# Graph attention in a four-layer kernel: 16-bit rows of keys, the subtraction of the maxima on GpSimd, five buffers for shares and logits

## The edit

The rows of keys are held as bf16 in DRAM and in SBUF, in both stages. In the sum, the subtraction of the maxima is executed by GpSimd and not by VectorE. `owned` (an edge's own logit and maximum) has five buffers where it had one, the bent logits get five buffers of their own, and GpSimd's program goes through `in_turn`.

```diff
-    def shift_dve(dve, i, j):
+    def bend_dve(dve, i, j):
         g = SLOTS * i + j
-        owned, shifted = m["owned"][:, :], cut(m["shifted"][j][:, :], t=T)
-        of_edge = owned.rearrange("p (t q) -> p t q", t=T)
+        of_edge, bent = cut(m["owned"][j][:, :], t=T), cut(m["bent"][j][:, :], t=T)
         dve.wait_ge(s["owned"], ONE + g + 1)
-        dve.wait_ge(s["shifted"], ONE + g)
+        if not (isinstance(i, int) and i == 0):
+            dve.wait_ge(s["shifted"], ONE + g - SLOTS + 1)
         nc.vector.tensor_reduce(of_edge, own(j)...).then_inc(s["united"], 1)
...
-        nc.vector.tensor_tensor(shifted, of_edge[:, :, 0:HEADS], cut(m["x_rows"][j][:, :], t=T)[:, :, F:XA], ALU.add).then_inc(s["logits"], 1)
+        nc.vector.tensor_tensor(bent, of_edge[:, :, 0:HEADS], cut(m["x_rows"][j][:, :], t=T)[:, :, F:XA], ALU.add).then_inc(s["logits"], 1)
         dve.wait_ge(s["logits"], ONE + g + 1)
-        nc.vector.scalar_tensor_tensor(shifted, shifted, ATT_SLOPE, shifted, ALU.mult, ALU.max).then_inc(s["bent"], 1)
-        dve.wait_ge(s["bent"], ONE + g + 1)
-        nc.vector.tensor_tensor(shifted, shifted, of_edge[:, :, HEADS:U_L], ALU.subtract).then_inc(s["shifted"], 1)
+        nc.vector.scalar_tensor_tensor(bent, bent, ATT_SLOPE, bent, ALU.mult, ALU.max).then_inc(s["bent"], 1)
+
+    def shift_pool(pool, i, j):
+        g = SLOTS * i + j
+        pool.wait_ge(s["bent"], ONE + g + 1)
+        nc.gpsimd.tensor_tensor(cut(m["shifted"][j][:, :], t=T), cut(m["bent"][j][:, :], t=T),
+                                cut(m["owned"][j][:, :], t=T)[:, :, HEADS:U_L], ALU.subtract).then_inc(s["shifted"], 1)
...
         @block.gpsimd
         def _(pool):
-            with pool.Fori(0, PITERS) as i:
-                for j in range(SLOTS):
-                    weigh_pool(pool, i, j)
+            in_turn(pool, lambda i, j: shift_pool(pool, i, j), lambda i, j: weigh_pool(pool, i, j), iters=PITERS)
...
-        m["key_rows"] = nc.dram_tensor("key_rows", (PCOLS, P), F32, kind="Internal").ap()
+        m["key_rows"] = nc.dram_tensor("key_rows", (PCOLS, P), BF16, kind="Internal").ap()
...
-                sb("rows_turned", 32 * P, into=inner)
+                sb("rows_turned", 32 * P, BF16, into=inner)
...
# key_row of both stages: F32 -> BF16; owned: one buffer -> five; bent: five new buffers
```

More of the change, by code:

```diff
@@ L1462, in ahead_dve @@
         if isinstance(i, int) and SLOTS * i + j == 0:
-            shift_dve(dve, i, j)
+            bend_dve(dve, i, j)
     def behind_dve(dve, i, j):
@@ L1469, in behind_dve @@
         if not (isinstance(i, int) and SLOTS * i + j == PGROUPS - 1):
-            shift_dve(dve, i + (j + 1) // SLOTS, (j + 1) % SLOTS)
+            bend_dve(dve, i + (j + 1) // SLOTS, (j + 1) % SLOTS)
     def pe_own(pe, i, j):
@@ L2379, in build @@
             with ExitStack() as inner:
-                for name, cols, dt in (("rows", T * XA, F32), ("index2", 2 * T, I32), ("key_row", T * P, F32), ("x_turned", T * P, F32)):
+                for name, cols, dt in (("rows", T * XA, F32), ("index2", 2 * T, I32), ("key_row", T * P, BF16), ("x_turned", T * P, F32)):
                     m[name] = [inner.enter_context(nc.sbuf_tensor(f"{name}_{nc.next_id()}", [P, cols], dt)) for j in range(SLOTS)]
@@ L2392, in build @@
                 sb("slab_turned", SLAB * P, into=inner); sb("sb_w_in", F, into=inner); sb("sb_bias", F, into=inner)
-                sb("both", NB * U_L, into=inner); sb("u_l", NB * PIECES * U_L, BF16, into=inner); sb("owned", T * U_L, into=inner)
-                for name, cols, dt in (("rows", T * (HF + HEADS), F32), ("x_rows", T * XA, F32), ("key_row", T * P, F32), ("shifted", T * HEADS, F32),
+                sb("both", NB * U_L, into=inner); sb("u_l", NB * PIECES * U_L, BF16, into=inner)
+                for name, cols, dt in (("rows", T * (HF + HEADS), F32), ("x_rows", T * XA, F32), ("key_row", T * P, BF16), ("shifted", T * HEADS, F32), ("owned", T * U_L, F32), ("bent", T * HEADS, F32),
                                        ("onehot", T * P, F32), ("hot_turned", T * P, BF16), ("own_block", PIECES * U_L, BF16)):
```

## The program it belongs to

```python
def _L2_gnn_ref(h, edge_index, w, fc_w, fc_b, bias):
    hp = jnp.einsum('nf,hfo->hno', h, w)
    a_src = jnp.einsum('hnf,f->hn', hp, w_src)
    a_dst = jnp.einsum('hnf,f->hn', hp, w_dst)
    e = a_src[:, src] + a_dst[:, dst] + fc_b[0]
    e = jax.nn.leaky_relu(e, negative_slope=0.2)
    seg_max = jax.ops.segment_max(e.T, src, num_segments=n)
    e = jnp.exp(e - seg_max.T[:, src])
    seg_sum = jax.ops.segment_sum(e.T, src, num_segments=n)
    att = e / seg_sum.T[:, src]
    msg = att[:, :, None] * hp[:, dst, :]
    agg = jax.vmap(lambda m: jax.ops.segment_sum(m, src, num_segments=n))(msg)
    return agg.mean(axis=0) + bias
```

## Baseline

| | |
|---|---|
| median of 3 executions | 27771.33 us |
| the profiled execution: its time, its span | 27815.51 us, 27813.6 us |
| busy in the whole span: PE, PEld, DVE, ACT, POOL | 78%, 50%, 63%, 18%, 59% |
| the gather of the attention | from 13217 to about 18012 us |
| the sum of the attention, its 725 groups | from 18043 to 19777 us |

### One profiled run, no edit

How to read it: one execution, slowest core, us unless ns; L and a number is a source line. 1 busy time by engine, 2 the same in 40 slices (tenths; PEclk the granted TensorE clock), 3 DMA queues, 4 the chain that set the end, 5 groups by cost and what they waited for, 6 DMA issues and landing times. The chain is left out here.

```text
span 27813.6 us, 597359 instructions
## 1 busy us (share of the span) xinstructions
PE 21669.2 (78%) x151931; PEld 13805.6 (50%) x151932; DVE 17529.5 (63%) x44312; ACT 5038.7 (18%) x13490; POOL 16528.8 (59%) x16857
## 2 busy tenths in 40 slices
PE   8777777666666999935999999766477777777777
PEld 6444444222222999932677776566433333333333
DVE  9311112666666444412666666599688888888888
ACT  4111111111111111101111111122122222222222
POOL 0577776777777777775777777555244434333343
PEclk9655555555555555555655556699799999999999
DMA  2211111322222111102333333656333333333333
GB/s 66 39 31 31 31 31 36 52 50 50 51 51 47 36 35 35 36 15 13 80 78 78 79 79 79 66 176 176 109 91 90 90 89 89 88 89 89 89 88 84
DMA packets 2741968, 1883.53 MB, mean 68 GB/s; under 512 B 1726619, under 2 KB 2207129, under 8 KB 2739878
## 3 DMA queue, kind: packets, MB, share of 16 engines
q1 hardware_dynamic: 1990758, 1336.42, 19.5%
q0 software_dynamic: 516000, 217.22, 7.0%
q10 hardware_dynamic: 234400, 322.98, 4.7%
HBM read 1625.81 MB, written 243.62 MB: 67 GB/s over the span
## 5 line engine op out<-in xcount | busy, mean ns | idle before, releaser
L2173 POOL DMA_INDIRECT rows_x<-x_table,index x3125 | 3039.2, 973 | 4914.6 <-DMA index<-in_src 4152.0
L1378 POOL DMA_INDIRECT rows<-x_table,index x3625 | 3460.7, 955 | 1521.6 <-issue 1254.1
L178 PE MATMUL banks<-rows,onehot 128*128 128x33 f32 (+1 forms) x14440 | 3384.2, 411 | 994.4 <-DVE onehot L112 541.6
L578 POOL DMA_INDIRECT rows<-x_table,index x3125 | 2956.0, 946 | 1853.9 <-DMA index<-in_src 927.0
L178 PEld LDWEIGHTS banks<-rows,onehot 128*128 128x128 f32 x14440 | 3215.7, 330 | 1293.2 <-issue 1292.5
L728 POOL DMA_INDIRECT rows<-x_table,index x3125 | 3140.2, 1005 | 1020.6 <-issue 952.2
L867 POOL DMA_INDIRECT bucket_pairs<-pair,place_int x3125 | 3009.3, 963 | 1030.9 <-issue 951.1
L1288 DVE CUSTOM_DVE_ANT_0 junk<-banks,mask 128x320 f32<-128x320 f32 x5800 | 2551.0, 487 | 1580.5 <-PE banks L1323 1559.6
L154 DVE TENSOR_TENSOR acc<-acc,banks 128x33 f32 (+1 forms) x1444 | 298.3, 207 | 3271.5 <-PE banks L178 3271.5
L1865 DVE TENSOR_TENSOR first<-banks,h 128x768 f32<-128x768 f32 x2500 | 1940.8, 818 | 546.0 <-issue 369.2
L1323 PE MATMUL banks<-x_turned,vectors_wide 32*128 32x320 f32 x11600 | 2179.1, 723 | 0.0
(11 more groups left out here) (418 smaller groups left out, 36898.2 us busy)
## 6 DMA issues: line engine op xcount, KB each, us to landing
key_row<-key_rows SPq DMA_DIRECT2D x1450, 320.0 KB
h<-hidden_dram SPq DMA_DIRECT2D x10000, 40.0 KB
key_row<-dst_rows SPq DMA_DIRECT2D x625, 320.0 KB
rows<-x_table,index POOLq DMA_INDIRECT x9875
a_dram<-a ACTq DMA_DIRECT2D x625, 160.0 KB
a<-a_dram ACTq DMA_DIRECT2D x625, 160.0 KB
rows_dram<-rows ACTq DMA_DIRECT2D x725, 90.0 KB
x_rows<-rows_dram SPq DMA_DIRECT2D x725, 90.0 KB
```

Of the source, the lines that this page charges most:

```text
L178: mm = nc.tensor.matmul(m["ps"][7][:, 0:width], m["onehot"][j % 3][:, t * P:(t + 1) * P], rows[:, t, :], start=t == 0, stop=t == T - 1)
L578: nc.gpsimd.indirect_dma_start(out=m["rows"][j][:, t * W:t * W + F], out_offset=None, in_=m["x_table"], in_offset=bass.IndirectOffsetOnAxi ...
L1378: nc.gpsimd.indirect_dma_start(out=m["rows"][j][:, t * XA:t * XA + F], out_offset=None, in_=m["x_table"], in_offset=bass.IndirectOffsetOnA ...
L2173: nc.gpsimd.indirect_dma_start(out=m["rows_x"][j][:, t * F:(t + 1) * F], out_offset=None, in_=m["x_table"], in_offset=bass.IndirectOffsetO ...
```

## On the chip

The edit cost 7.8% of the run time.

The changed kernel takes 29947.81 us (median of 8 executions, 29923.08 to 29956.4) where the kernel before takes 27780.01 us (8 executions): a ratio of 1.0779, 95% interval 1.0767 to 1.0791. The change costs 2168 us.

The account below looks back on a forecast made before the run. The prediction took a ring through GpSimd, TensorE and VectorE to bound the sum: 5.3 us a group, 2.9 us more than before, 725 times, 2,110 us more. Likeliest 29,880 us in all, range 28,950 to 30,100.

Parts of the forecast that it names:

- The ring: In the sum, GpSimd's subtraction and multiplication, TensorE's product, VectorE's addition and logits follow one another within each group: 5.3 us.
- The subtraction and its handovers: In the sum, GpSimd's small subtraction with its handover was estimated at about 0.25 us a group.
- The handover to the product: In the sum, 0.15 us from GpSimd's multiplication until TensorE's product starts.
- The clock stays at 1.2 GHz: In the sum, TensorE, busy only some 55%, stays at the lower clock (0.50), giving 5.3 us a group.
- the ring at the higher clock: In the sum, with the fast product of 1.36 us: 4.1 us a group, 29,000 us in all.
- The two one-hot operations hide in the wait: In the sum, VectorE's two one-hot operations fit into its waiting time; no time of their own was added.
- The smaller rows of keys bring nothing to some tens of us: In both stages, smaller key rows save traffic, which sets neither stage's pace: nothing to some tens of us.
- The way to the other side: In the sum, if no ring closed, only VectorE's saving (about 130 us) remains: 27,640 us; chance of faster 0.04.

## Looking back

### Why the prediction was right in the main, and where it missed

The main cause of the outcome is the order of GpSimd's two operations. Subtracting for group g+1 ahead of multiplying for group g makes the multiplication wait for VectorE's logits of g+1, while VectorE adds the product of g before it forms the logits of g+2. So subtraction, multiplication, product, addition and logits follow one another once in every group: a ring. With only that wait put into the kernel before, nothing else changed, the kernel took 30,054 us; with the two operations in the other order and all else of the change kept, 27,836 us, against 29,948 us for the change and 27,771 us for the kernel before.

- **The ring, forecast at 5.3 us a group**: measured 5.38 (3898 us for 725 groups). Of its terms the multiplication (1.26 us), the product (2.54), the handover from product to addition (0.15, from the end of one to the start of the other) and the stretch from the addition to the bent logits (0.91) came as forecast. The subtraction and its handovers were put at 0.25 us and took 0.35; the subtraction alone took 0.23 us in the 143 groups where VectorE's one-hot didn't run beside it, and about 0.30 us in the others. The handover to the product was put at 0.15 us and took 0.15 or 0.33. These make up the small difference, 0.08 us a group, some 60 us in all.
- **The clock stays at 1.2 GHz**: right. The granted clock was 0.50 in the whole sum, TensorE busy for 49% of it (55% was forecast), with pauses of 2.6 to 2.9 us ahead of each product. With seven 128x128 matmuls a group that nobody reads put into the pause the clock was 1.00 and the kernel took 29,085 us. That is close to the 29,000 us that the forecast gave for the ring at the higher clock, so the two parts of the loss were also sized nearly right: about 1320 us for the ring, about 850 us for the clock. The Trainium skill, "TensorE: Matmul & The Clock Gate", section "HAM oscillation — how this bites in real kernels", tells of a loop in which each short burst of matmuls is followed by a longer wait for input, so that every burst starts at the lower clock, and advises to arrange the loop so that TensorE stays at the higher one. The trace agrees with the first (a product of 2.54 us, then a pause of 2.6 to 2.9 us, at 0.50 throughout), and the added matmuls bear out the second. But the forecast's reason was thin: it took from another stage, busy for 79% of its time at the lower clock, that a ring with less would stay there, and the kernel with the added matmuls was busy for 75% at the full clock. The share of busy time alone did not decide it, so this step was in part lucky. It also placed the first fast product of the kernel before three groups after the slow one; the trace has it two groups after, which changes nothing in the sum.
- **The two one-hot operations hide in the wait**: right. VectorE's idle time ahead of the addition was 2287 us.
- **The smaller rows of keys bring nothing to some tens of us**: right in size, not in its reason. Alone they made the kernel 60 us faster (27,711 us). The forecast spoke of traffic alone; VectorE's one-hot from the row of keys also became shorter, 0.38 us for 0.55, and the sum 28 us shorter with it. The gather was 51 us shorter in the changed kernel, where DMA moved 52 GB/s in place of 77 and the granted clock was 0.63 in place of 0.60; what shortened it was not tested.
- **The way to the other side, 27,640 us if the order on GpSimd didn't close a ring**: this step failed. It took the 0.18 us a group that VectorE saves as a gain of about 130 us. With the ring opened, the kernel took 27,836 us, 125 us more than with the 16-bit rows of keys alone (27,711 us), and the sum grew by 71 us against the kernel before (1805 against 1734). Before the change, the path from one group's logits to the addition of its product and on to the next logits took about 4.4 us over two groups (exponential 0.22, multiplication 1.26, product 1.36, addition to logits 1.1, and the handovers), 2.2 us each, barely less than VectorE's own 2.24 us in most groups. GpSimd's 0.30 us and one more handover, in place of VectorE's 0.21, bring it to about 4.6 us, so this path sets the pace there and VectorE waits (305 us idle ahead of the addition, where it was 55 us). Of what is left up to the 2.49 us a group, part lies in the groups near the turn of the loop, which are longer in every kernel, and part goes with a slower product: it took over 1.5 us in 184 of the 725 groups, and in 75 with the 16-bit rows of keys alone. The term was VectorE's saving; what stood in its place was a second bound just beneath the first, and more time at TensorE's lower clock, whose cause stays open.

### What to carry to other kernels

When an operation moves to another engine, write down that engine's new order and follow one group around: an operation for g+1 put ahead of one for g is harmless only if g+1 doesn't need, through any other engine, what g is about to produce. Before counting an unloaded engine as a gain, size the next bound, here the latency of the path over two groups, less than 0.1 us a group beneath. And where a ring leaves TensorE idle for most of each turn, its matmuls may have to be priced at the lower clock: here that was 1.17 us of the 2.99 us lost in each group.

### What the runs showed of the hardware

- VectorE's one-hot from the row of keys (a `tensor_scalar` in SBUF) and GpSimd's multiplication hold each other up: the one that starts later is lengthened, and its record contains the wait: 1.48 us for 0.55, or 1.50 us for 1.26, with 32-bit keys. In the changed kernel the 16-bit one-hot took up to 1.39 us for 0.38. The larger one-hot of VectorE, a `tensor_tensor` with one operand in PSUM, ran beside the multiplication at its usual 0.81 us. The Trainium skill, "SBUF — State Buffer", section "Who interferes with whom", says that `tensor_scalar` can enter modes that take a port pair shared with GpSimd for the whole instruction, and that the engine that comes second fully blocks; the trace agrees nearly, as the later operation ended 0.14 to 0.2 us sooner than its own length after the first one's end.
- VectorE's addition of two operands in SBUF (20 columns, 0.18 us) was also held up where it began during GpSimd's multiplication: up to 0.70 us with the subtraction on GpSimd in the other order, 29 us in all.
- The 16-bit source made the one-hot with a 16-bit result faster, 548 to 381 ns for 640 columns, but not the mask of the gather, whose result is 32-bit: 553 and 554 ns. The Trainium skill, "VectorE: DVE Perf Modes", section "What auto-detection actually checks", makes it a condition of two of the faster modes, the fastest among them, that every tensor is 16-bit; the two operations agree.
- GpSimd's subtraction of 20 columns took 0.23 us by itself and 0.30 us with VectorE's one-hot beside it, its multiplication of 640 columns 1.26 us, so most of the small one is not in its columns; VectorE took 0.18 us for it.
